# Cross-attention with folded weights: the values' weight products in the last eight steps, the first query fold split by head

### What does this kernel compute?

```python
def xattn(hidden_q, kv_c, Wq, w_kc_q, w_kc_kv, W_qr, W_kr, Wo):   # B, S, DIM = 4, 256, 256; H, K, D_C, D_CQ, R = 16, 128, 64, 192, 64
    q_hk = (hidden_q @ Wq.T).reshape(b, s, H, K)
    q_big = jnp.einsum('bshk,hkq->bshq', q_hk, w_kc_q)
    kv_rope = kv_c * cos[None] + _rotate_half(kv_c) * sin[None]
    q_r = jnp.einsum('bshq,hqr->bhsr', q_big, W_qr)
    k_r = jnp.einsum('bld,hdr->bhlr', kv_rope, W_kr)
    attn = jax.nn.softmax(jnp.einsum('bhsr,bhlr->bhsl', q_r, k_r), axis=-1)
    ctx_c = jnp.einsum('bhsl,bld->bhsd', attn, kv_rope)
    ctx_lat = jnp.einsum('bhsd,hkd->bshk', ctx_c, w_kc_kv)
    return ctx_lat.reshape(b, s, H * K) @ Wo.T
x = x + jnp.tanh(g_xattn[0]) * xattn(_layernorm(x), ctx_512, ...)
x = x + jnp.tanh(g_ffn[0]) * (_layernorm(x) @ (weight * scale_weight[:, None]).T + bias)
```

### What was edited?

The values' products no longer stand at b = 0 of pairs 1 to 7 and at step 30: `fold_n(n)` stands at step 24 + n, one in each of the last eight steps, and its bank and waits follow. Its weights get two buffers, `wo[:, 0]` and `wo[:, 1]`, both loaded in the opening ahead of the second load of `f1w`; the load for n + 2 follows `fold_n(n)`. The first query fold of pairs 3 to 7 is split by head, one head at b = 0 and one at b = 1, each with its own copy to `g_sb`; that of pair 2 stays whole at step 1. Ahead of `turn_context(1)` TensorE now waits for the low part of the last values' product.

```diff
@@ -141,9 +141,14 @@
 
             return ps_f if p < 2 else ps_i(4 * (p - 2) + b)
 
+        def n_of(p, b):
+
+            n = 4 * p + b - (STEPS - NP)
+            return n if n >= 0 else None
+
         def ps_n(p):
 
-            return ps_i(4 * p + 4 if p < NP - 1 else 4 * p + 2)
+            return ps_i(STEPS - NP + p)
 
         def ps_o(t):
 
@@ -164,7 +169,8 @@
 
         x_in = [sem(f"x_in{i}") for i in range(3)]
         kvr_in, ident_in, gate_in = sem("kvr_in"), sem("ident_in"), sem("gate_in")
-        f1w_in, wq_in, wkr_in, wo_in = sem("f1w_in"), sem("wq_in"), sem("wkr_in"), sem("wo_in")
+        f1w_in, wq_in, wkr_in = sem("f1w_in"), sem("wq_in"), sem("wkr_in")
+        wo_in = [sem(f"wo_in{i}") for i in range(2)]
         ffn_in, small_in = sem("ffn_in"), sem("small_in")
         qhm_in = [sem(f"qhm_in{b}") for b in range(B)]
         mrow_in = [sem(f"mrow_in{b}") for b in range(B)]
@@ -239,7 +245,8 @@
             load(kvr[:], kv_rope, kvr_in)
             load(x_sb[:, 4:, :], x[:, 4:, :], x_in[2])
             load(gate[:], gates.partition_broadcast(P), gate_in)
-            load(wo[:], w_o[0], wo_in)
+            load(wo[:, 0], w_o[0], wo_in[0])
+            load(wo[:, 1], w_o[1], wo_in[1])
 
             def copy_queries(e_pair, b):
 
@@ -261,13 +268,13 @@
                 load(buf, src, landed)
 
 
-            reload(f1w[:], w_f1[1], f1_done, 1, f1w_in)
+            reload(f1w[:], w_f1[1], f1_done, 2, f1w_in)
             reload(wq[:], w_q[1], f2_done, 1, wq_in)
             reload(wkr[:], w_kr[1], f3_done, 1, wkr_in)
             load(ffn_raw[:], w_ffn, ffn_in)
             load(rowo[:], rows_o.partition_broadcast(P), small_in)
             copy_queries(0, 0)
-            reload(f1w[:], w_f1[2], f1_done, 2, f1w_in)
+            reload(f1w[:], w_f1[2], f1_done, 4, f1w_in)
             copy_queries(0, 1)
             put_maxima(0, 0)
             reload(wq[:], w_q[2], f2_done, 2, wq_in)
@@ -282,10 +289,11 @@
                         copy_queries(p + (b + 3) // B, (b + 3) % B)
                     if b == 0 and is_at_most(p, NP - 3):
                         reload(wkr[:], w_kr[p + 2], f3_done, p + 2, wkr_in)
-                    if b == 0 and p >= 1:
-                        reload(wo[:], w_o[p], nf_done, p, wo_in)
+                    n = n_of(p, b)
+                    if n is not None and n + 2 < NP:
+                        reload(wo[:, n % 2], w_o[n + 2], nf_done, n + 1, wo_in[n % 2])
                     if b == 1 and is_at_most(p, NP - 4):
-                        reload(f1w[:], w_f1[p + 3], f1_done, p + 3, f1w_in)
+                        reload(f1w[:], w_f1[p + 3], f1_done, 2 * (p + 3), f1w_in)
                     if b == 2 and is_at_most(p, NP - 4):
                         reload(wq[:], w_q[p + 3], f2_done, p + 3, wq_in)
 
@@ -333,8 +341,12 @@
         @block.scalar
         def _(act):
             def fold_g(p):
-                wait(act, f1_done, p + 1)
-                nc.scalar.activation(g_sb[:], ps_w(p, 1)[:, 0:P], ACT.Copy).then_inc(g_set, 1)
+                wait(act, f1_done, 2 * p + 2)
+                nc.scalar.activation(g_sb[:], ps_w(p, 1)[:, 0:P], ACT.Copy).then_inc(g_set, 2)
+
+            def fold_g_half(p, h):
+                wait(act, f1_done, 2 * p + h + 1)
+                nc.scalar.activation(g_sb[:, R * h:R * h + R], ps_w(p, h)[:, 0:R], ACT.Copy).then_inc(g_set, 1)
 
             def fold_mt(p):
                 wait(act, f2_done, p + 1)
@@ -401,16 +413,15 @@
                     keys_high(B - 1)
                     queries_high(0, B - 1)
                     fold_m(1)
-                if b == 0 and p >= 1:
-                    fold_n(p - 1)
-                if b == 1 and is_at_most(p, NP - 3):
-                    fold_g(p + 2)
-                if b == 2:
-                    if is_at_most(p, NP - 3):
-                        fold_mt(p + 2)
-                    elif p == NP - 1:
-                        fold_n(p)
-                if b == 3 and is_at_most(p, NP - 3):
+                if n_of(p, b) is not None:
+                    fold_n(n_of(p, b))
+                elif g == 1:
+                    fold_g(2)
+                elif b < 2 and g > 0:
+                    fold_g_half(p + 2, b)
+                elif b == 2:
+                    fold_mt(p + 2)
+                elif b == 3:
                     fold_m(p + 2)
                 if isinstance(p, int) and p == NP - 1 and b + 2 < B:
                     maxima_row(p, b + 2)
@@ -646,11 +657,9 @@
                         queries_low(p + (b + 3) // B, (b + 3) % B)
                     if looks_2 and not opening:
                         maxima(p2, b2, 0, 1)
-                    if b == 0 and p >= 1:
-                        fold_n(p - 1)
-                    if b == 2 and p == NP - 1:
-                        fold_n(p)
-                    if b == 3 and is_at_most(p, NP - 3):
+                    if n_of(p, b) is not None:
+                        fold_n(n_of(p, b))
+                    elif b == 3:
                         fold_m(p + 2)
                     if b >= 2:
                         context(p, b - 2)
@@ -721,19 +730,20 @@
                 return nc.tensor.matmul(o, lhsT=lhsT, rhs=rhs, start=first, stop=last)
 
 
-            def fold_1(p):
+            def fold_1(p, o, heads=(0, 1)):
 
                 wait(pe, f1w_in, 16 * (p + 1))
                 kcq = f1w[:, 0:2 * 2 * K].rearrange("q (c h k) -> q c h k", c=2, h=2)
                 wqr = f1w[:, 2 * 2 * K:].rearrange("q (c h r) -> q c h r", c=2, h=2)
-                for h in range(2):
+                for h in heads:
+                    at = R * (h - heads[0])
                     for c in range(2):
-                        ins = mm(ps_w(p, 1)[:, R * h:R * h + R], kcq[:, c, h, :], wqr[:, c, h, :], c == 0, c == 1)
-                ins.then_inc(f1_done, 1)
+                        ins = mm(o[:, at:at + R], kcq[:, c, h, :], wqr[:, c, h, :], c == 0, c == 1)
+                ins.then_inc(f1_done, len(heads))
 
             def fold_2(p):
 
-                wait(pe, g_set, p + 1)
+                wait(pe, g_set, 2 * p + 2)
                 wait(pe, wq_in, 16 * (p + 1))
                 for h in range(2):
                     ins = mm(ps_w(p, 2)[R * h:R * h + R, 0:DM], g_sb[:, R * h:R * h + R], wq[:, h, :], True, True)
@@ -749,10 +759,10 @@
 
             def fold_n(p):
 
-                wait(pe, wo_in, 16 * (p + 1))
+                wait(pe, wo_in[p % 2], 16 * (p // 2 + 1))
                 for h in range(2):
-                    ins = mm(ps_n(p)[DC * h:DC * h + DC, 0:DM], wo[:, DC * h:DC * h + DC],
-                             wo[:, 2 * DC + DM * h:2 * DC + DM * h + DM], True, True)
+                    ins = mm(ps_n(p)[DC * h:DC * h + DC, 0:DM], wo[:, p % 2, DC * h:DC * h + DC],
+                             wo[:, p % 2, 2 * DC + DM * h:2 * DC + DM * h + DM], True, True)
                 ins.then_inc(nf_done, 1)
 
             def queries(p, b):
@@ -782,12 +792,12 @@
             def folded(g):
 
                 p, b = g // B, g % B
-                if b == 0 and p >= 1:
-                    wait(pe, nlo_set, p)
-                if b == 2 and p == NP - 1:
-                    wait(pe, nlo_set, NP)
-                if 1 <= b and 0 <= p <= NP - 3:
-                    wait(pe, (None, g_set, mtsb_set, mlo_set)[b], p + 3)
+                if g > 0 and n_of(p, b) is not None:
+                    wait(pe, nlo_set, n_of(p, b) + 1)
+                elif g > 0 and b < 2:
+                    wait(pe, g_set, 2 * (p + 2) + b + 1)
+                elif g > 0:
+                    wait(pe, (mtsb_set, mlo_set)[b - 2], p + 3)
 
             def scores_t(p, b):
 
@@ -856,7 +866,7 @@
                 mm(ps_b(b)[:, 0:S], ident4, turned[:, b * S:(b + 1) * S], True, True).then_inc(k_done, 1)
 
 
-            fold_1(0)
+            fold_1(0, ps_w(0, 1))
             pe.wait_ge(ident_in, 16)
             turn_rows(0)
             fold_2(0)
@@ -865,10 +875,10 @@
             keys(0)
             queries(0, 0)
             keys(1)
-            fold_1(1)
+            fold_1(1, ps_w(1, 1))
             pe.wait_ge(klo_set, 1)
             scores(0, 0, 0)
-            pe.wait_ge(g_set, 2)
+            pe.wait_ge(g_set, 4)
             scores(0, 0, 1)
             queries(0, 1)
 
@@ -928,15 +938,18 @@
                         scores_t(0, 1)
                         wait(pe, mlo_set, 2)
                         scores(0, 2, 1)
-                    elif b == 0:
+                    if not opening:
                         wait(pe, phi_set, g)
-                        fold_n(p - 1)
-                    elif is_at_most(p, NP - 3):
-                        wait(pe, phi_set, g)
-                        (None, fold_1, fold_2, fold_3)[b](p + 2)
-                    elif p == NP - 1 and b == 2:
-                        wait(pe, phi_set, g)
-                        fold_n(p)
+                        if n_of(p, b) is not None:
+                            fold_n(n_of(p, b))
```

(11 more changed lines are left out.)

### What did one profiled run look like?

One profiled execution on the slowest core, in us unless ns is written; L12 is line 12 of the kernel. 1 busy time (PEld: TensorE's weight loads), 2 busy tenths in 40 slices (PEclk: granted clock), 3 DMA queues, 4 the chain that ended last, 5 costly groups with the idle time before them and its releaser, 6 DMA issues.

```text
span 183.2 us, 4653 instructions
## 1 busy us (share of the span) xinstructions
PE 168.4 (92%) x1768; PEld 147.8 (81%) x1768; DVE 136.4 (74%) x313; ACT 124.9 (68%) x241; POOL 79.0 (43%) x50
## 2 busy tenths in 40 slices
PE   0889995999999999999999999988999999999993
PEld 0667864898898988988988889877768999999992
DVE  3766876878787788778877878777765487777863
ACT  3358886787888788888888788879798633333410
POOL 0062001766545664566446654675466411111220
PEclk9999999999999999999999999999999999999999
DMA  5995322424433432541542421312210001000003
GB/s 158 342 263 188 86 47 51 116 77 115 109 103 90 122 94 65 124 134 30 147 106 83 115 54 36 101 35 48 52 63 4 0 0 32 29 31 30 2 0 115
DMA packets 10133, 15.56 MB, mean 85 GB/s; under 512 B 1536, under 2 KB 4864, under 8 KB 10112
## 3 DMA queue, kind: packets, MB, share of 16 engines
q1 hardware_dynamic: 10112, 15.28, 30.0%
HBM read 9.96 MB, written 1.05 MB: 60 GB/s over the span
## 4 chain that ended last, share of the span: by engine, by line
PE 72%; DVE 15%; DMA 6%; ACT 3%; issue 2%; SPq 0%; DVEq 0%
PE ps_t L721 20%; PE ps_a L721 20%; PE ps_c L721 15%; PE ps_s L721 9%; DVE mx L560 8%; DMA f1w<-w_f_dram 6%; DVE q_hl L553 5%; PE ps_s L809 3%; PE ps_t L835 2%; PE ps_s L835 2%; PE ps_t L970 1%; DVE y L700 1%; ACT L435 1%; ACT p_f L398 1%; ACT xn L380 1%
## 5 line engine op out<-in xcount | busy, mean ns | idle before, releaser
L321 POOL TENSOR_TENSOR p_lo<-p_f,p_hi 128x1024 f16<-128x1024 f32 x32 | 68.5, 2141 | 51.9 <-ACT p_hi L418 44.7
L560 DVE TENSOR_REDUCE mx<-ps_s 128x2 f32<-128x512 f32 x64 | 44.0, 691 | 15.4 <-PE ps_s L721 14.4
L398 ACT ACTIVATE p_f<-ps_t 128x1024 f32<-128x1024 f32 x32 | 32.7, 1022 | 11.1 <-PE ps_t L721 11.1
L418 ACT ACTIVATE p_hi<-ps_t 128x1024 f16<-128x1024 f32 x32 | 32.8, 1024 | 0.0
L356 ACT ACTIVATE q_hl<-ps_a 64x256 fp32r<-64x256 f32 x64 | 24.2, 379 | 8.6 <-PE ps_a L721 8.3
L553 DVE TENSOR_TENSOR q_hl<-ps_a,q_hl 64x256 fp32r<-64x256 f32 x64 | 27.0, 422 | 3.2 <-ACT q_hl L356 1.7
L721 PEld LDWEIGHTS ps_c<-v_hi,p_hi 128*128 128x128 f16 x256 | 23.7, 98 | 6.2 <-issue 3.7
L721 PE MATMUL ps_c<-v_hi,p_hi 128*128 128x65 f16 x256 | 26.9, 196 | 0.1
L721 PE MATMUL ps_c<-v_lo,p_hi 128*128 128x64 f16 x256 | 26.7, 193 | 0.0
L721 PE MATMUL ps_c<-v_hi,p_lo 128*128 128x65 f16 x256 | 26.7, 193 | 0.0
L721 PE MATMUL ps_s<-k_hi,q_hl 128*128 128x256 f32 x128 | 25.5, 283 | 0.3 <-DVE m_lo L506 0.3
(11 more groups left out here) (121 smaller groups left out, 361.0 us busy)
## 6 DMA issues: line engine op xcount, KB each, us to landing
q_hm<-q_hl SPq DMA_DIRECT2D x32, 128.0 KB, 2.3
wo<-w_o_dram SPq DMA_DIRECT2D x8, 320.0 KB, 2.9
f1w<-w_f_dram SPq DMA_DIRECT2D x8, 288.0 KB, 3.0
wq<-w_q_dram SPq DMA_DIRECT2D x8, 256.0 KB, 2.8
out_dram<-y SPq DMA_DIRECT2D x8, 128.0 KB, 1.8
kvr<-kv_rope_dram SPq DMA_DIRECT2D x1, 640.0 KB, 6.2
x_sb<-x_rows_dram SPq DMA_DIRECT2D x2, 256.0 KB, 3.7
wkr<-w_kr_dram SPq DMA_DIRECT2D x8, 64.0 KB, 2.1
```

The lines of the kernel that those rows point to most:

```text
L321: nc.gpsimd.tensor_tensor(p_lo[:, b].rearrange("p j h s -> p (j h s)"), p_f32[:, b % 2, :], p_hi[:, b].rearrange("p j h s -> p (j h s)"), ...
L398: nc.scalar.activation(p_f32[:, b % 2, :], scores_t, ACT.Exp)
L418: nc.scalar.activation(p_hi[:, b].rearrange("p j h s -> p (j h s)"), scores_t, ACT.Exp).then_inc(phi_set, 1)
L560: nc.vector.tensor_reduce(mx[:, b, 2 * h:2 * h + 2], ps_s[:, h, :].rearrange("p (c l) -> p c l", c=SC), AX_X, ALU.max).then_inc(max_set, 1)
```

### How long did it take before?

| | |
|---|---|
| median of 3 runs | 185.67 us (185.6 to 185.92) |
| profiled execution | 185.07 us, span 183.2 us |
| granted TensorE clock | 1.0 of full speed over the span |
| TensorE busy | 168.4 us (92%) |
| VectorE busy | 136.4 us (74%) |
| ScalarE busy | 124.9 us (68%) |
| chain that ended last | PE 72%, DVE 15%, DMA 6%, ACT 3%, issue 2% |
| copy of one values' product, ACT `n_hi` L350 | 0.37 us each |
| subtraction for its low part, DVE `n_lo` L506 | 0.43 us each |

### What did the forecast say?

TensorE, busy nearly throughout the steps and closing part, with VectorE limiting steps without a fold; +1.25 - 0.8 - 0.1 + 0.6 + 1.2 = +2.15 us, taken as 187.7 us as some opening shift may be absorbed; range 186.6 to 188.6.

### Faster or slower?

The edit cost 2.8% of the run time.

The changed kernel takes 191.32 us (median of 4 runs, 189.95 to 193.4) against 185.77 us for the kernel before (4 runs, 185.6 to 185.92). The ratio is 1.0275, with a 95% interval of 1.0208 to 1.0341; the changed kernel's run of 193.4 us, with a mean clock of 0.964, is left out of the ratio as disturbed, and is in the median. The profiled execution took 189.95 us, with a span of 188.2 us against 183.2: 5.0 us more.

A forecast was written before the change was run, and what follows sets the result against it.

The forecast's parts named there:

- the chain shifts by all of it: +1.25: In the opening: f1w lands about 1.25 us later behind the extra 320 KB of wo, delaying the chain by +1.25 us.
- the queue's term: Opening's load queue, 261 GB/s: another 320 KB of wo ahead of f1w makes it land about 1.25 us later.
- the pairs: Pairs 1 to 5: b = 0 falls to about 3.67 us, b = 1 and 2 gain little; -0.16 each, -0.8.
- The 3.88: Length in us read for a step with a values' product, bound by TensorE, against 3.67 with no fold.
- The way to a faster kernel that the forecast named: Halves avoid TensorE's stall at step starts, 0.5 us a pair, 2.5 in all; opening mostly hides the load; about 185.0 us.
- the steps from 24 on: Steps 24 to 28: the values' products fill TensorE's wait, about -0.1 us together.
- the end: No slack: step 29's product +0.6 us; step 31's, through ScalarE and VectorE before the transposes, +1.2 us.

### Why was the prediction wrong?

The forecast was 187.7 us with a range of 186.6 to 188.6, slower; the direction was right and the size was not: 191.32 us was measured.

- **Main cause.** One load of 320 KB, the second buffer of the values' weights, stands ahead of the second load of f1w (the weights of the first query fold) in the opening's queue. It costs 3.7 of the 5.0 us between the profiled executions. It costs twice: f1w lands 1.59 us later (15.60 against 14.01 us), and after the longer wait TensorE's granted clock falls to 0.50, 1.2 GHz in place of 2.4, from 18 to 20 us and again from 32 to 34 us, so that the way from the fold that f1w feeds to step 2 takes 20.29 us and not 18.22. The kernel before with nothing but such a load added took 189.48 us against 186.21, with the same two losses (1.39 and 2.01 us). The changed kernel with the load moved to step 19 took 187.74 us.
- **The step that failed** is "the chain shifts by all of it: +1.25". The wait was taken as a pure shift of what follows, at an unchanged speed. In the profile before TensorE waited 0.59 us for f1w and the clock stayed at 1.00; in the changed kernel it waited 2.30 us, and 2.07 us more were lost behind the wait. With seven products of no use in that wait, and nothing else changed, the clock stayed at 1.00 and the way from the fold to step 2 took 18.18 us, though the fold itself started 1.03 us late behind the products. With four such products, and a small VectorE product moved out of step 1, f1w landed as late as in the changed kernel, the clock stayed at 1.00 in the profiled execution, and the span fell from 188.2 to 186.0 us. The page "TensorE: Matmul & The Clock Gate" of the Trainium skill, in its section "What's actually happening", says that activity is what releases the throttle and gives 1.2 and 2.4 GHz as the two rates; the trace agrees, with 0.50 and 1.00 of the full clock.
- **What is not settled about the clock.** Of the 2.07 us, 1.18 fell before step 0, 0.03 in it and 0.86 in step 1 (4.54 against 3.68 us). The drop in step 1 also came once with the opening undisturbed, and TensorE was about as little busy ahead of it in the kernel before, where the clock stayed up (0.94 us of the stretch from 30 to 32 us, against 0.89). Runs of the kernel before have mean clocks from 0.982 to 1.000 with times from 184.57 to 187.32 us. The load in the opening makes drops the rule (the four runs of the changed kernel are between 0.964 and 0.982, the four of the kernel before with a load added between 0.969 and 0.991), but the second drop may be partly chance. What decides between an execution with it and one without was not found.
- **The size of the queue's term** was 320 KB at the 261 GB/s of the stretch from 12 to 14 us, 1.25 us; the changed kernel's trace has 1.59, and that of the kernel before with a load added 1.39. Without the load the fold started at 14.36, 14.19 and 13.44 us in three kernels with the same opening, so a difference of 0.3 us from one execution to another says little.
- **Right in sum, wrong in its parts: the pairs.** The split of the first fold and the emptied first step of a pair were put at -0.16 us for each of pairs 1 to 5, -0.8 in all: the first step of a pair was to fall from 3.88 to 3.67 us, and the next two to gain little. Steps 20 to 23 take 14.68 us after and 14.82 before, and the way from step 2 to step 24 is 0.69 us shorter. But the first step of the four, 20, took 3.70 us before and 3.67 after; the gain lies in the second, where the whole fold stood, 3.83 us before and 3.66 after, and the third lost 0.05. The 3.88 was read from a row of the chain at 132.33 us that is only the end of its transpose, which starts at 132.16: that step, 28, took 3.71 us. That the sum came out near is luck. The way to a faster kernel that the forecast named, 0.5 us a pair, did not appear.
- **Wrong sign, small: the steps from 24 on.** Steps 24 to 28 were to gain 0.1 us, as the values' products would fill TensorE's waits. Up to the start of step 28 they lost 0.20 (14.89 against 14.69 us for steps 24 to 27), nearly all in step 27, 3.82 against 3.67. In that step VectorE waited 0.21 us for ScalarE's copy of the queries, which stood behind the copies of a values' product and of the feed-forward weights; ScalarE made that last copy in step 27 of the kernel before too, where no values' product was to be copied.
- **Near in sum, not in its parts: the end.** A product in step 29 was put at +0.6 and the last one's way through ScalarE and VectorE ahead of the transposes of tile 1 at +1.2 (its own terms, 141.22 + 0.37 + 0.43, give 142.02 us and not 141.95), 1.8 together. Step 29 takes 3.11 us and not 2.65, +0.46; from step 30 to the transposes it is +1.55, and 0.17 comes back later: 1.84. The transposes began 0.10 us after the last subtraction, and 0.83 us after the last exponential where 0.73 was forecast, as the mechanism says. Not seen was that a step's weight product holds the bank of the very next step's transposed scores: in step 30 these wait for the low part of the product of step 29, for which TensorE waited 0.17 us; the last exponential ended 6.66 us after the start of step 30 and not 6.41. With the load moved and the last product in a bank that the transposes don't use, the way was 0.63 us shorter and the median 0.54 us lower than with the load moved alone.
- **The sum.** The placement of the products costs 1.3 us from step 2 on (-0.69 + 0.65 + 1.55 - 0.17), where 0.9 was forecast. With the load moved to step 19 and the small VectorE product moved to the closing part, which leaves that placement, the kernel took 187.28 us against 186.22, a ratio of 1.0047 (1.0008 to 1.0086). Without the clock's 2.07 us the profiled execution would be 2.9 us above the one before; the forecast was 2.15, and the 0.8 between is the queue (0.34), the pairs (0.11), steps 24 to 28 (0.29) and the end (0.04). The clock's loss alone would have put the time outside the range. The profiled execution took 189.95 us at a mean clock of 0.982; the other runs took 190.75, 191.9 and 193.4 us at 0.973, 0.973 and 0.964.

### What carries over to other kernels?

Look at what a second buffer does to the queue of the opening. Its first load is work that nothing needs yet, and here 320 KB of it moved the load that the chain waited for by 1.4 to 1.6 us; it belongs behind every load that the chain waits for. Where a change lengthens a wait of TensorE, price the wait and then the stretch behind it at the lower clock as well, or look for work that can fill the wait. A product whose result must go through two other engines is free only as long as its bank is not the next thing that TensorE wants.

### What did the runs show of the hardware beside this?

A VectorE operation on one number per partition can take 2 us. `ga`, a product of two SBUF inputs of 128x1, took 0.15 us in the changed kernel, where GpSimd was idle, 0.62 us in the kernel before and 2.04 us with the load in step 19; in the last two it ended within 0.03 us of one of GpSimd's subtractions of 2.1 us. First the kernel before, `ga` and GpSimd, then the changed one:

```profile
32.79 0.62 DVE L625 TENSOR_TENSOR ga<-tanhs,vinv 128x1 f32<-128x1 f32 x1
```

```profile
31.26 4.23 POOL L321 TENSOR_TENSOR p_lo<-p_f,p_hi 128x1024 f16<-128x1024 f32 x2 [7.24 <-issue]
```

```profile
36.45 0.15 DVE L636 TENSOR_TENSOR ga<-tanhs,vinv 128x1 f32<-128x1 f32 x1
```

```profile
32.66 2.13 POOL L329 TENSOR_TENSOR p_lo<-p_f,p_hi 128x1024 f16<-128x1024 f32 x1 [6.91 <-issue]
36.63 2.15 POOL L329 TENSOR_TENSOR p_lo<-p_f,p_hi 128x1024 f16<-128x1024 f32 x1 [1.84 <-ACT p_hi L429]
```

In the kernel before it ends at 33.41, the first of the two subtractions at 31.26 + 2.12 = 33.38. "SBUF — State Buffer" of the Trainium skill, in "SBUF: two separate sides", says that a VectorE operation with two SBUF inputs and a GpSimd operation that reads SBUF exclude each other for the length of an instruction; the rows agree. With the load in step 19, `ga` started at 33.15 us, about 0.1 us after GpSimd's second subtraction, and ended with it at 35.19. What this costs hangs on when the two start: step 2 took 3.71 us in the kernel before and in the changed one, 4.82 with the load in step 19, and 3.71 again with `ga` moved to where GpSimd is idle.
